# A graph-attention kernel: pair-wise one-hot tiles, and statistics and payload products made on GpSimd

## What was changed

The eight tiles of a group, until now the innermost index of `rows_b`, `e_hot`, `e_unit`, `e_one` and `e_put`, are laid out as four pairs: pair, column, member of the pair. GpSimd multiplies `e_one` by the two payload pieces (`put`); `e_one` has two buffers. `bn_aggr` is gone: GpSimd joins the two halves of each row's statistics (`moments`), and makes `n_bias` (`shift`). Of the eight rows of a group ScalarE normalizes six and VectorE two, without the ReLU, which `n_hT` and `a_T` now get as they are copied out of PSUM. TensorE places a group ahead of the first transposes of its step. Loads of `n_x` are issued one group earlier, the first two `e_hot` are built during the setup, and the engines start on waits of their own in place of the common `s_ready`. ScalarE's last `t_low` copy and its counts are issued inside the loop.

```diff
-        rows_b = sb("rows_b", [128, 128, EG], BF16)
+        rows_b = sb("rows_b", [128, PAIRS, 128, 2], BF16)
         upto = sb("upto", [128, 2, 128], BF16)
         all_ones = sb("all_ones", [128, 128])
-        e_hot = sb("e_hot", [128, GB, 128, EG], BF16)
-        e_unit = sb("e_unit", [128, GB, 128, EG], BF16)
+        e_hot = sb("e_hot", [128, GB, PAIRS, 128, 2], BF16)
+        e_unit = sb("e_unit", [128, GB, PAIRS, 128, 2], BF16)
...
-        e_one = sb("e_one", [128, FIELDS * CAP, EG], BF16)
-        e_put = sb("e_put", [128, GB, 2, FIELDS * CAP, EG], F16)
+        e_one = sb("e_one", [128, 2, PAIRS, FIELDS * CAP, 2], BF16)
+        e_put = sb("e_put", [128, GB, PAIRS, 2, FIELDS * CAP, 2], F16)
...
         def columns_of(tiles, count):
 
-            return tiles.unsqueeze(1).to_broadcast([128, count, EG])
+            return tiles.rearrange("p (q t) -> p q t", t=2).unsqueeze(2).to_broadcast([128, PAIRS, count, 2])
 
         def sort_pool(pool):
-            for g in range(NG):
-                hold(pool, se_hot, g + 1)
+            def unit(g):
+                pool.wait_ge(se_hot, g + 1)
                 pool.tensor_tensor(e_unit[:, g % GB], e_hot[:, g % GB],
                                    columns_of(unit_b[:, EG * g:EG * g + EG], 128), ALU.mult).then_inc(se_unit, 1)
+
+            def moments(g):
+                b, parts = g % GB, parts_of(g)
+                mean, spread = (n_stats[0:parts, b, :, n:6:3] for n in (1, 2))
+                pool.wait_ge(sn_stats, g + 1)
+                pool.tensor_tensor(n_dif[0:parts, b], mean[:, :, 0], mean[:, :, 1], ALU.subtract).then_inc(sn_gap, 1)
+                pool.tensor_tensor(n_half[0:parts, b], mean[:, :, 0], mean[:, :, 1], ALU.add).then_inc(sn_sum, 1)
+                pool.tensor_tensor(n_own[0:parts, b], spread[:, :, 0], spread[:, :, 1], ALU.add).then_inc(sn_sum, 1)
+                pool.wait_ge(sn_gap, 2 * g + 1)
+                pool.tensor_tensor(n_gap[0:parts, b], n_dif[0:parts, b], n_dif[0:parts, b],
+                                   ALU.mult).then_inc(sn_gap, 1)
+                pool.wait_ge(sn_sum, 3 * g + 2)
+                pool.tensor_scalar(n_half[0:parts, b], n_half[0:parts, b], -0.5, None, ALU.mult).then_inc(sn_sum, 1)
+                pool.wait_ge(sn_gap, 2 * g + 2)
+                pool.tensor_scalar(n_gap[0:parts, b], n_gap[0:parts, b], D / 4.0, None, ALU.mult).then_inc(sn_var, 1)
+                pool.wait_ge(sn_var, 2 * g + 1)
+                pool.tensor_tensor(n_var[0:parts, b], n_gap[0:parts, b], n_own[0:parts, b], ALU.add).then_inc(sn_var, 1)
+
+            def shift(g):
+                b, parts = g % GB, parts_of(g)
+                pool.wait_ge(sn_rstd, g + 1)
+                pool.wait_ge(sn_sum, 3 * g + 3)
+                pool.tensor_tensor(n_bias[0:parts, b], n_half[0:parts, b], n_rstd[0:parts, b],
+                                   ALU.mult).then_inc(sn_bias, 1)
+
+            def put(g):
+                need(pool, se_placed, g - GB + 1)
+                pool.wait_ge(se_one, g + 1)
+                for x in range(2):
+                    pool.tensor_tensor(e_put[:, g % GB, :, x], e_one[:, g % 2],
+                                       columns_of(piece_h[:, x, EG * g:EG * g + EG], FIELDS * CAP),
+                                       ALU.mult).then_inc(se_put, 1)
+
+            unit(0)
+            unit(1)
+            for g in range(ND + 1):
+                if g + 2 < NG:
+                    unit(g + 2)
+                moments(g)
+                put(g)
+                shift(g)
...
                 for j in range(EG):
-                    last = dve.tensor_tensor_reduce(e_skip[:, j, :], p_rank[:].rearrange("p (c t) -> p t c", t=EG)[:, j],
-                                                    e_hot[:, g % GB, :, j], 1.0, 0.0, ALU.mult, ALU.add,
-                                                    e_raw[:, g % GB, j:j + 1])
+                    last = dve.tensor_tensor_reduce(e_skip[:, j, :],
+                                                    p_rank[:].rearrange("p (q c t) -> p q t c", t=2, q=PAIRS)
+                                                    [:, j // 2, j % 2], e_hot[:, g % GB, j // 2, :, j % 2], 1.0, 0.0,
+                                                    ALU.mult, ALU.add, e_raw[:, g % GB, j:j + 1])
                 last.then_inc(se_seen, 1)
...
-                b, at, width = g % GB, slice(EG * g, EG * g + EG), FIELDS * CAP
+                b, width = g % GB, FIELDS * CAP
                 dve.wait_ge(se_row, g + 1)
-                dve.tensor_tensor(e_one[:], rows_b[:, 0:width], columns_of(e_row[:, b], width),
+                need(dve, se_put, 2 * (g - 1))
+                dve.tensor_tensor(e_one[:, g % 2], rows_b[:, :, 0:width], columns_of(e_row[:, b], width),
                                   ALU.is_equal).then_inc(se_one, 1)
-                need(dve, se_placed, g - GB + 1)
-                dve.wait_ge(se_one, g + 1)
-                for x in range(2):
-                    dve.tensor_tensor(e_put[:, b, x], e_one[:], columns_of(piece_h[:, x, at], width),
-                                      ALU.mult).then_inc(se_put, 1)
+
+            def norm(g):
+                b, parts = g % GB, parts_of(g)
+                dve.wait_ge(sn_bias, g + 1)
+                need(dve, sn_hout[b], 16 * (g // GB))
+                for j in range(BY_ACT, EG):
+                    dve.tensor_scalar(n_h[0:parts, b, j, :], n_x[0:parts, b, j, :], n_rstd[0:parts, b, j:j + 1],
+                                      n_bias[0:parts, b, j:j + 1], ALU.mult, ALU.add).then_inc(sn_hv, 1)
 
             def step(g):
                 b, at = g % GB, slice(EG * g, EG * g + EG)
                 ranked = g < NG
                 if ranked:
...
-                if dense(g - 1):
-                    parts, b1 = parts_of(g - 1), (g - 1) % GB
-                    dve.wait_ge(sn_rstd, g)
-                    dve.scalar_tensor_tensor(n_bias[0:parts, b1, :], n_mv[0:parts, b1, :, 0], -1.0,
-                                             n_rstd[0:parts, b1, :], ALU.mult, ALU.mult).then_inc(sn_bias, 1)
-                if ranked:
+                    if g + 2 < NG:
+                        hot(g + 2)
                     dve.wait_ge(se_seen, g + 1)
                     dve.tensor_copy(e_count[:, b, :], e_raw[:, b, :]).then_inc(se_count, 1)
-                if g + 2 < NG:
-                    hot(g + 2)
+                if dense(g - 1):
+                    norm(g - 1)
                 if ranked:
                     dve.wait_ge(se_count, g + 1)
                     dve.tensor_tensor(e_field[:, b, :], e_count[:, b, :], shift_i[:, at],
                                       ALU.logical_shift_right).then_inc(se_field, 1)
-                if ranked:
-                    dve.wait_ge(se_field, g + 1)
-                    dve.tensor_scalar(e_rank[:, b, :], e_field[:, b, :], (1 << BITS) - 1, None,
-                                      ALU.bitwise_and).then_inc(se_rank, 1)
                 if dense(g):
                     parts = parts_of(g)
                     dve.wait_ge(sn_x[b], 16 * (g // GB) + 16)
                     for j in range(EG):
-                        dve.bn_stats(n_stats[0:parts, b, j, :], n_x[0:parts, b, j, :]).then_inc(sn_stats, 1)
-                if ranked:
-                    dve.wait_ge(se_rank, g + 1)
-                    dve.tensor_tensor(e_row[:, b, :], e_rank[:, b, :], first_f[:, at], ALU.add).then_inc(se_row, 1)
-                if dense(g):
-                    dve.wait_ge(sn_stats, EG * g + EG)
-                    for j in range(EG):
-                        dve.bn_aggr(n_mv[0:parts, b, j, :], n_stats[0:parts, b, j, :]).then_inc(sn_mv, 1)
+                        last = dve.bn_stats(n_stats[0:parts, b, j, :], n_x[0:parts, b, j, :])
+                        if ranked and j == 0:
+                            dve.wait_ge(se_field, g + 1)
+                            dve.tensor_scalar(e_rank[:, b, :], e_field[:, b, :], (1 << BITS) - 1, None,
+                                              ALU.bitwise_and).then_inc(se_rank, 1)
+                        if ranked and j == 2:
+                            dve.wait_ge(se_rank, g + 1)
+                            dve.tensor_tensor(e_row[:, b, :], e_rank[:, b, :], first_f[:, at],
+                                              ALU.add).then_inc(se_row, 1)
+                    last.then_inc(sn_stats, 1)
                 if ranked:
                     put(g)
 
...
-                    for j in range(4 * half, 4 * half + 4):
-                        act.activation(n_h[0:parts1, b1, j, :], n_x[0:parts1, b1, j, :], ACT.Relu,
+                    for j in range(BY_ACT // 2 * half, BY_ACT // 2 * half + BY_ACT // 2):
+                        act.activation(n_h[0:parts1, b1, j, :], n_x[0:parts1, b1, j, :], ACT.Identity,
                                        bias=n_bias[0:parts1, b1, j:j + 1],
                                        scale=n_rstd[0:parts1, b1, j:j + 1]).then_inc(sn_h, 1)
 
```

(96 more changed lines are left out.)

## The program it belongs to

```python
h = jnp.maximum(_layernorm(x, axis=-1), 0.0)          # eps 1e-5
rowEmb, colEmb = h[src], h[dst]
q = (rowEmb @ qW).reshape(-1, 4, 32)
k = (colEmb @ kW).reshape(-1, 4, 32)
v = (colEmb @ vW).reshape(-1, 4, 32)
att = jnp.clip(jnp.einsum('ehd,ehd->eh', q, k), -10.0, 10.0)
expAtt = jnp.exp(att)
attNorm = jax.ops.segment_sum(expAtt, src, num_segments=n_nodes)[src]
res = ((expAtt / (attNorm + 1e-8))[:, :, None] * v).reshape(-1, 128)
out = x + jax.ops.segment_sum(res, src, num_segments=n_nodes)
```

## Where the time went without the edit

| | before |
|---|---|
| time, median of 3 runs | 1111.45 us (1109.29 to 1112.25) |
| profiled execution, its own time | 1107.01 us |
| its span | 1105.3 us |
| TensorE matmul busy | 905.3 us (82%) |
| VectorE busy | 969.7 us (88%) |
| ScalarE busy | 828.0 us (75%) |
| GpSimd busy | 587.0 us (53%) |
| mean HBM traffic | 171 GB/s |

### One profiled run, no edit

How to read it: one execution, slowest core, us unless ns; L and a number is a source line. 1 busy time by engine, 2 the same in 40 slices (tenths; PEclk the granted TensorE clock), 3 DMA queues, 4 the chain that set the end, 5 groups by cost and what they waited for, 6 DMA issues and landing times.

```text
span 1105.3 us, 27282 instructions
## 1 busy us (share of the span) xinstructions
PE 905.3 (82%) x5866; PEld 748.2 (68%) x5866; DVE 969.7 (88%) x4355; ACT 828.0 (75%) x2494; POOL 587.0 (53%) x574
## 2 busy tenths in 40 slices
PE   3788888888888408898888889898998998899996
PEld 1566555556556407777777778787887887788885
DVE  7999999999999266899999999888887888888887
ACT  2678877777878507788778788787887887788885
POOL 3222222222222016677677677677776777777773
PEclk9999999999999759999999999999999999999999
DMA  2466666665665224566566566566665666656664
GB/s 82 178 228 221 221 221 229 229 229 215 223 218 213 100 70 114 147 164 164 154 159 164 157 165 162 156 166 169 162 169 154 166 167 163 165 159 170 163 170 102
DMA packets 199434, 188.67 MB, mean 171 GB/s; under 512 B 21529, under 2 KB 172433, under 8 KB 199375
## 3 DMA queue, kind: packets, MB, share of 16 engines
q1 hardware_dynamic: 182991, 154.43, 44.3%
q0 software_dynamic: 16384, 33.59, 12.8%
HBM read 111.04 MB, written 76.89 MB: 170 GB/s over the span
## 4 chain that ended last, share of the span: by engine, by line
issue 37%; DVE 32%; POOL 17%; DMA 6%; PE 4%; ACT 2%; POOLq 0%; ACTq 0%; DVEq 0%; SPq 0%
POOL a_h L820 17%; DVE e_skip L553 10%; DVE n_stats L596 6%; DMA a_h<-h_rows,a_idx 5%; DVE e_hot L546 2%; DVE n_mv L603 2%; DVE e_put L566 2%; DVE e_one L561 1%; DMA n_x<-in_x 1%; DVE e_row L599 1%; ACT a_off L932 1%; DVE t_left L753 1%; DVE t_slots L751 1%; PE p_q L700 1%; PE p_tab L983 1%
## 5 line engine op out<-in xcount | busy, mean ns | idle before, releaser
L820 POOL DMA_INDIRECT a_h<-h_rows,a_idx x512 | 491.7, 960 | 251.3 <-issue 173.4
L926 ACT ACTIVATE a_T<-p_tab 128x512 f32<-128x512 f32 x256 | 152.7, 597 | 101.8 <-PE p_tab L986 94.5
L540 POOL TENSOR_TENSOR e_unit<-e_hot,unit_b 128x1024 bf16<-128x1024 bf16 x49 | 93.1, 1901 | 251.6 <-DVE e_hot L546 251.6
L634 ACT ACTIVATE n_h<-n_x,n_bias,n_rstd 128x128 f32<-128x128 f32 (+1 forms) x392 | 161.0, 485 | 38.6 <-DVE n_bias L577 38.6
L983 PE MATMUL p_tab<-ident,a_h 128*128 128x128 f32 x512 | 105.5, 288 | 76.9 <-DMA a_h<-h_rows,a_idx 74.3
L965 PE MATMUL p_q<-a_res,a_hot 128*98 128x132 f32 x1024 | 158.5, 277 | 7.5 <-DVE a_res L887 5.0
L965 PEld LDWEIGHTS p_q<-a_res,a_hot 128*98 128x98 f32 x1024 | 139.9, 165 | 33.3 <-DVE a_mean L881 8.7
L932 ACT ACTIVATE a_off<-iota_f,place_col 128x98 f32<-128x98 f32 x512 | 161.8, 367 | 0.0
L700 PE MATMUL p_q<-q_w,n_hT 128*128 128x128 f32 (+1 forms) x784 | 111.9, 287 | 58.5 <-ACT n_q L629 57.5
L975 PE MATMUL p_hT<-a_q,a_T 98*128 98x128 f32 x1024 | 156.9, 275 | 0.7 <-ACT a_T L926 0.7
L700 PEld LDWEIGHTS p_q<-q_w,n_hT 128*128 128x128 f32 (+1 forms) x784 | 102.0, 196 | 77.7 <-ACT n_q L629 70.7
(11 more groups left out here) (107 smaller groups left out, 1610.6 us busy)
## 6 DMA issues: line engine op xcount, KB each, us to landing
a_q<-q_rows SPq DMA_DIRECT2D x256, 98.0 KB
a_x<-in_x SPq DMA_DIRECT2D x255, 98.0 KB
out<-a_out SPq DMA_DIRECT2D x255, 98.0 KB
n_x<-in_x SPq DMA_DIRECT2D x48, 512.0 KB, 5.1
h_rows<-n_h SPq DMA_DIRECT2D x48, 512.0 KB, 2.7
q_rows<-n_q SPq DMA_DIRECT2D x48, 512.0 KB, 3.9
a_h<-h_rows,a_idx POOLq DMA_INDIRECT x512
n_x<-in_x SPq DMA_DIRECT2D x1, 424.0 KB
```

What stands on the lines that cost most here:

```text
L634: act.activation(n_h[0:parts1, b1, j, :], n_x[0:parts1, b1, j, :], ACT.Relu, bias=n_bias[0:parts1, b1, j:j + 1], scale=n_rstd[0:parts1, b1 ...
L820: pool.indirect_dma_start(a_h[:, b, j, :], None, h_dram, bass.IndirectOffsetOnAxis(ap=a_idx[:, b, j:j + 1], axis=0)).then_inc(sa_h[b], 16)
L926: act.activation(a_T[:, bh % 2].rearrange("p a b -> p (a b)"), p_aT[bh % 2][:], ACT.Copy).then_inc(sa_Tc, 1)
```

## Forecast, written ahead of the run

It bounded the changed kernel by a two-group loop, 6.3 us a group, with GpSimd nearly full, and took 6.1: 45 us less over 49 groups, about 2 us from the start, the attention unchanged, giving 1065 us, range 1040 to 1097.

## Timing with the edit

Slower: a run takes 4.5% more time than it did.

The changed kernel takes 1160.46 us (1158.9 to 1162.24, four runs), the kernel before 1111.01 us in the same comparison: a ratio of 1.0448, with a 95% interval of 1.0422 to 1.0474. It is slower by some 50 us, where 46 us less had been forecast. The profiled execution has a span of 1159.9 us.

The account below looks back on a forecast made before the run.

Parts of the forecast that it names:

- 6.1 us a group: First stage, per group of 1,024 edges: 6.1 us in place of 7.03, 49 x 0.93 = 45 us less.
- a loop over two groups: Statistics 5.5 us, moments 1.5, products 1.9, placing 2.0, transposes and counts 1.7: 12.6 us, 6.3 a group.
- What bounds the kernel before: Kernel before, sort and dense part: VectorE sets the pace, busy for 98.05 of 100 us.
- What VectorE gives up and takes on: VectorE per group: 1.5 us less for aggregations, products, a wait and n_bias; two normalizations added at 0.3 us; 5.85 us alone.
- the wait between e_one and the first product: VectorE, per group: most of this wait goes, 0.15 us of the 0.49 us between their starts.
- GpSimd's operations: GpSimd, per group: e_unit's product 1.89 us, two payload products 1.9, eight small operations 1.6; 5.4 us, nearly full.
- the eight small operations: GpSimd, per group: eight small operations, most of them chained, perhaps 1.6 us.
- The forecast's one way to a slower kernel: GpSimd's small operations and pairwise products at 1.6 times the estimates: 7.5 us a group, 1134 us; chance of slower 0.09.
- The placing matmuls: TensorE: 2.0 us for eight, now ahead of the counts that release VectorE; a denser e_put may shorten them.
- an earlier start: Start of the kernel: the counting starts earlier, about 2 us less.

## Looking back

### Why the prediction was wrong

The forecast was 1065 us (1040 to 1097), from 6.1 us a group; the kernel took 1160 us at 8.28 us a group.

**The steps that failed.** The forecast let VectorE and GpSimd run beside each other at their own rates, 5.85 and 5.4 us a group, and bounded the two only by a loop over two groups. Two things were missing: a lap of waits that runs once per group, and operations of VectorE that are held while a GpSimd product runs. Of the 2.18 us a group between forecast and measurement, cutting the lap, by doing VectorE's two normalizations one turn of the loop later, gave back 0.64. The kernel still took 1121 us then, outside the forecast's range, with VectorE busy for 100 of 100 us at 7.64 us a group. Held time, an estimated 3 us of that group, is larger than the 1.54 us that are left; this part is argued from durations.

**The main cause of the loss.** The change closed a lap through GpSimd and VectorE that has to be run once for every group. GpSimd makes n_bias behind the two payload products; VectorE's two normalizations wait for n_bias and stand ahead of its statistics; GpSimd's moments wait for the statistics; and the next payload products stand behind the moments. With TensorE kept at full clock this lap is the whole chain of waits, 8.13 us from products to products: 2.48 us products, 0.17 n_bias, 2.15 normalization, some 1.8 statistics and the small operations among them, 1.4 moments. Doing the two normalizations one turn later, with no work moved, cut it: 7.64 us a group and 1.010 of the time before, in place of 1.045, so about 39 of the 50 us. Giving them to ScalarE cut it too (0.989). With the products back on VectorE the lap is shorter than what VectorE has to do, held time included: it was busy for 98.5 of 100 us (0.996). Both together gave 0.983, not the 0.94 of two costs that add. At the forecast's own prices the lap would have been short: 1.9 us products, 0.2 n_bias, 0.3 normalization and the 3.2 measured for the rest make an estimated 5.6 us, below the 6.1 that it took. The lap sets the pace because the hold is in it, with 2.15 us for 0.3 and 2.48 for 1.9.

**What bounds the kernel before.** That VectorE sets the pace was right: it was busy for 98 of 100 us.

**What VectorE gives up and takes on.** The forecast said 1.5 us of its own work less per group and 0.3 us more, 5.85 us in all. The products and aggregations did go. (Of its 1.5 us, the wait between e_one and the first product was 0.10 us and not 0.15.) The two normalizations take about 0.5 us when nothing holds them, not 0.3. And the forecast missed a gain: reading the ranks back, eight operations a group, went from 379 to 281 ns each as the step between the elements read fell from eight to two; at a start every 0.21 us in place of 0.30, this is 0.7 us a group. VectorE's own work was not the step that failed.

**Holds.** This step was absent. In the changed kernel GpSimd works 69 us in 100 in place of 27, and beside its products VectorE's e_hot takes 1.17 us in place of 0.68, the copy of eight numbers 1.00 in place of 0.17, and the pair of normalizations 2.15 in place of 0.5, each ending with the product beside it: 3.0 us a group. Of this 1.6 us, at e_unit, lie in the lap. With the lap cut VectorE was full, and by its average durations it was again held for some 3 us of the 7.64, which leaves it an estimated 4.6 us of its own, less than the 5.85 of the forecast. But as long as the lap is closed, held time is not a sum to be added up: with the copy and the normalizations exchanged for forms that were not held (which leaves two rows of eight unnormalized), the hold fell on the next operation, e_field (0.15 to 1.45 us), and the kernel took 1.043 in place of 1.045. The Trainium skill says in "SBUF — State Buffer", section "Who interferes with whom", that VectorE's second pair of SBUF ports is also GpSimd's, that whichever instruction comes second waits for the whole of the first, and that copies, casts and tensor_scalar can use it, as do operations with two SBUF inputs beside a GpSimd instruction that reads SBUF. By that rule, the trace agrees: just these were held, while the rank reads, which have one input in PSUM, stayed at 0.28 us beside the products.

**GpSimd's operations.** The forecast put the two products at 1.9 us and the eight small operations at 1.6. The small ones came to 1.6, the products to 2.48, since the first took 1.04 us and the second 1.45, with VectorE's e_hot getting in between. That is 0.6 us a group too little. The forecast's one way to a slower kernel, GpSimd full because its operations take 1.6 times the estimate, is not what happened: GpSimd was idle for 31 us in 100.

**The loop.** The forecast did count a loop over two groups, statistics, moments, products, placing, transposes and counts, at 12.6 us. That loop was the wrong one: it began at a VectorE that waited only for the counts, and left out that VectorE's statistics stand behind n_bias. The chain of the changed kernel leaves the products, goes over TensorE and ScalarE to n_bias and back over VectorE, 17.26 us for two groups (n_bias at 196.50 and at 213.76); two laps of 8.13 us make 16.26 of it.

**TensorE.** The placing matmuls did become shorter, as guessed (2.01 us for eight before, 0.64 at full clock). TensorE now waits for the products, 42.5 us between 100 and 300 us, some 3 us in every second group. In this stage its granted clock was 0.82 in place of 1.00, a mixture of its two levels, and the forecast assumed full clock. In one group the four count matmuls took 1.92 us, in the next 1.03. Filling the idle time with matmuls by zero brought the clock to 1.00 and took 1.7% off the time, about 19 of the 50 us. This share overlaps with the lap's, and is not to be added to it: with the normalization one turn later the clock rose to 0.89 by itself.

**Start and end.** The forecast gave 2 us to an earlier start. The first e_unit starts at 12.5 us in place of 12.3: nothing. The end gained 10 us instead, from the last e_unit to the finished table. The wait for the last load of n_x, 4.6 us of VectorE, is gone from it; what made the rest is not shown.

**What stays open.** How long the lap would be with no hold in it was not measured: the exchange of operations moved the hold but did not take it out. The durations suggest 8.1 - 1.6 = 6.5 us, by argument alone. Nor was the hold taken out with the lap cut, so the share of held time in the miss is an estimate from durations.

### What to carry to other kernels

Before moving work to an idle engine, write down for each result that it makes which instruction of the busy engine waits for it, and what stands behind that instruction in the busy engine's program; where the way leads back to the moved work, its whole length is a lower bound of the loop, whatever the shares of busy time say. Here taking one consumer a turn later gave back about 39 us, while exchanging the held operations in the lap for faster ones changed nothing clear of noise. When VectorE's small operations suddenly end together with GpSimd's large ones, look at which pairs run beside each other: freeing one of them only lets the next run into the hold.

### What the runs showed of the hardware

- A VectorE operation on eight numbers was held for the rest of a GpSimd product: the float-to-integer copy 1.00 us in place of 0.17, e_rank 1.14 us on average in place of 0.15, e_field 1.88 in place of 0.15. bn_stats (about 275 ns), the rank reads from PSUM (280 ns) and a tensor_reduce (281 ns for 128 columns) were not held. The hold works both ways: the second payload product took 1.45 us with e_hot just ahead of it, the first 1.04.
- Elements two apart in place of eight: 379 to 281 ns for a rank read from PSUM; 412 to 220 ns for a placing matmul at full clock, whose weight load went from 144 to 97 ns. The Trainium skill, "SBUF — State Buffer", section "Door 1: The DMA port swizzle", tells of lines of 16 bytes in SBUF, with a price for each crossing into a new one, and of 8 bytes in PSUM. The steps here fell from 16 to 4 bytes in SBUF, and the trace agrees with the shorter times. In PSUM they fell from 32 to 8, by which every element would still stand in a line of its own. No run changed the step alone.
